# First attention of a two-layer gated cross-attention kernel: a new order of the steps in a slot, and the power of the sums of squares taken unit by unit

### What is the reference?

```python
def _L0_xattn_ref(hidden_states, encoder_hidden_states, Wq, Wk, Wv, Wo, gq, gk):
    def rmsnorm(x, g, eps=1e-5):
        var = jnp.mean(jnp.square(x), axis=-1, keepdims=True)
        return x * jax.lax.rsqrt(var + eps) * g
    q = (hidden_states @ Wq).reshape(B, Sq, H, D)
    k = (encoder_hidden_states @ Wk).reshape(B, Skv, H, D)
    v = (encoder_hidden_states @ Wv).reshape(B, Skv, H, D)
    q, k = rmsnorm(q, gq), rmsnorm(k, gk)
    scores = jnp.einsum('bqhd,bkhd->bhqk', q, k) * scale
    attn = jax.nn.softmax(scores, axis=-1)
    out = jnp.einsum('bhqk,bkhd->bqhd', attn, v)
    return out.reshape(B, Sq, H * D) @ Wo
...
x = x + jnp.tanh(g_xattn[0]) * _L0_xattn_ref(_layernorm(x, axis=-1), ctx_1024, ...)
x = x + jnp.tanh(g_ffn[0]) * _L0_ffn_ref(_layernorm(x, axis=-1), ...)
```

### What does the change do?

The order list of the first attention is rewritten. K, its copy (Kc), its squares (Kq) and its sums (Kr), as well as Q, its transposes (TQ), squares and sums, are issued one slot earlier, so five key tiles are kept and not four, and the list begins at slot -8. Within a slot the steps stand in another order: the query copy (Qc) and the split of the transposed probabilities (Th, Tl) move from the slot's end to its beginning or middle, the exponential (EX) to its end; GpSimd now has Rp, KH, Tl, RT, where it had Rp, RT (every second slot), KH, Tl. RT takes 8 values per partition for one unit in every slot (for the unit one later than KH's) and not 16 for two units in every second slot. SyncE sends both pairs before it fetches either. The loads, the weights and the layer-norm steps are shifted to fit, and the tanh of the gates gets a step of its own.

```diff
--- before.py
+++ after.py
@@ -403,13 +403,16 @@
 DRAINED = {"Qc": "Q", "RL": "RT", "PL": "RK"}
 
 
+KEYS = 5
+
+
 def first_order():
 
 
     opening = """
-        WK0 CT0 CT1 LNA0 K0 Kc0 Kq0 K1 Kc1 Kr0 Kq1 LNB0 K2 Kc2 Kr1 Kq2 WQ0 K3 Kc3 Kr2 Kq3 X0 X1 Kr3 GN0"""
-    lead = {-7: "WK1", -6: "WQ1", -5: "VT0 VT1", -4: "VT2 VT3 CN0", -3: "VO0", -2: "WK2 VO1", -1: "WQ2 VO2", 0: "VO3", 1: "WK3 VO4", 2: "WQ3 VO5", 3: "VO6", 4: "VO7"}
-    norm = {0: "LA0", 1: "LA1", 2: "LA2", 3: "LA3", 4: "LM0", 5: "LB0", 6: "LB1", 7: "LB2", 8: "LB3 CT0", 10: "CT1"}
+        WK0 CT0 CT1 LNA0 K0 Kc0 Kq0 K1 Kc1 Kr0 Kq1 LNB0 K2 Kc2 Kr1 Kq2 X0 X1 K3 Kc3 Kr2 Kq3 WQ0 Kr3 GN0"""
+    lead = {-8: "WK1", -7: "WQ1", -6: "VT0 VT1", -5: "VT2 VT3 CN0", -4: "VO0", -3: "WK2 VO1", -2: "WQ2 VO2", -1: "VO3", 0: "VO4", 1: "WK3 VO5", 2: "WQ3 VO6", 3: "VO7", 10: "GT0"}
+    norm = {0: "LA0", 1: "LA1", 2: "LA2", 3: "LA3 LM0", 4: "LB0", 5: "LB1", 6: "LB2", 7: "LB3 CT0", 8: "CT1"}
     order = []
 
     def words(text, group=0):
@@ -425,41 +428,43 @@
         else:
             words(word)
     fed = 0
-    for v in range(-7, U + LAG):
+    for v in range(-8, U + LAG):
         s = v + 2 - LAG
-        if 0 <= v < U - H and v % H == 9:
-            words("X0 X1", v // H + 1)
         unit(v + 2, "S")
-        unit(v + 6, "TQ", "Qq")
+        unit(v + 3, "Qc")
+        unit(s + 1, "Th")
+        unit(v + 7, "TQ")
         unit(v, "R", "Rp")
         if v < U:
             unit(v - 1, "TV")
         unit(v + 3, "KT")
         unit(v + 2, "Sm")
+        unit(v + 7, "Qq")
+        if 0 <= v < U - H and v % H == 8:
+            words("X0 X1", v // H + 1)
+        unit(v + 4, "KH")
+        unit(s, "C")
+        unit(s + 1, "Tl")
+        if v + 7 > 3:
+            unit(v + 7, "K")
+        unit(v + 3, "KTc")
+        if v + 6 > 3:
+            unit(v + 6, "Kr")
+        unit(v + 7, "Qr")
+        unit(v + 5, "RT")
+        unit(s, "Ch", "Cl")
+        unit(s - 1, "W")
+        if s > 1 and s % H in (1, 15):
+            words("E0" if s % H == 15 else "E1", s // H - (s % H == 1))
         unit(v + 1, "EX")
-        unit(s, "C")
-        if v + 6 > 3:
-            unit(v + 6, "K")
-        if v + 5 > 3:
-            unit(v + 5, "Kr")
-        unit(v + 6, "Qr")
-        if v % 2 == 0:
-            unit(v + 4, "RT")
-        unit(v + 4, "KH")
+        if v + 7 > 3:
+            unit(v + 7, "Kc", "Kq")
+        if 0 <= s < U - H and s % H == 15:
+            words("CN0", s // H + 1)
+        unit(v + 8, "Q")
         words(lead.get(v, ""))
-        unit(s - 1, "W")
         if 0 <= v < U - H:
             words(norm.get(v % H, ""), v // H + 1)
-        if s >= 0 and (s % H, s // H) in ((15, s // H), (1, s // H)) and s > 1:
-            words("E0" if s % H == 15 else "E1", s // H - (s % H == 1))
-        unit(s, "Ch", "Cl")
-        if 0 <= s < U - H and s % H == 15:
-            words("CN0", s // H + 1)
-        unit(v + 3, "KTc", "Qc")
-        if v + 6 > 3:
-            unit(v + 6, "Kc", "Kq")
-        unit(s + 1, "Th", "Tl")
-        unit(v + 7, "Q")
         if v == U - 1:
             unit(v, "TV")
         if s == U - 14:
@@ -501,7 +506,7 @@
         kt = sb("kt", [P, 2, QH * P])
         sb("gap_codes", [P, 32])
         xt = pair("xt", [P, KD, N])
-        k_raw = sb("k_raw", [P, 4, QH * P])
+        k_raw = sb("k_raw", [P, KEYS, QH * P])
         xn = sb("xn", [P, GB, D])
         q_sq, k_sq = sb("q_sq", [P, 2, QH, P + 1]), sb("k_sq", [P, 2, QH, P + 1])
         nmax, nbias, den, rden = (sb(n, [P, 2, QH]) for n in ("nmax", "nbias", "den", "rden"))
@@ -553,14 +558,17 @@
             def queries_of(t):
                 sp.dma_start(w["q_raw"][:, :, columns(t)], a["L0_xattn_Wq"].rearrange("(k p) n -> p k n", p=P)[:, :, columns(t)]).then_inc(sem(f"wq_loaded{t}"), 16)
 
-            def swap(p, made, source, via, sent, target, landed, free, taken):
+            def send(p, made, source, via, sent, landed):
                 s = p % 2
                 sp.wait_ge(sem(made), 2 * p + 2)
                 if p >= 2:
                     sp.wait_ge(sem(f"{landed}{s}"), 64 * (p // 2))
                 sp.dma_start(via[s], source[:, s, :, :, :].rearrange("p j u x -> p (j u x)")).then_inc(sem(sent), 16)
+
+            def fetch(p, via, sent, target, landed, free):
+                s = p % 2
                 if p >= 2:
-                    sp.wait_ge(sem(free), taken)
+                    sp.wait_ge(sem(free), 2 * p - 2)
                 sp.wait_ge(sem(sent), 16 * (p + 1))
                 rows = via[s].rearrange("(i r) (j x) -> j r i x", i=4, j=4)
                 for j in range(4):
@@ -576,29 +584,32 @@
             queries_of(1)
             sp.dma_start(w["v_raw"][:, :], a["L0_xattn_Wv"]).then_inc(sem("wv_loaded"), 16)
             sp.dma_start(w["o_raw"][:, :, :], a["L0_xattn_Wo"].rearrange("(h d) e -> d h e", d=P)).then_inc(sem("wo_loaded"), 16)
-            for v in range(-5, U + 1):
-                if v % 2:
-                    p = (v + 5) // 2
-                    if p < U // 2:
-                        swap(p, "q_blocks_made", q_blocks, staged[1], "q_blocks_sent", q_turned, "q_landed", "q_copied", 2 * p - 2)
-                elif v >= 2:
-                    p = (v - 2) // 2
-                    swap(p, "blocks_made", blocks, staged[0], "blocks_sent", turned, "landed", "pt_ready", 2 * p - 2)
-                if v in (-5, -4):
-                    keys_of(v + 7)
-                    queries_of(v + 7)
-                if v in (-3, -2, -1):
-                    tokens(v + 4)
-                if v == 0:
+            for v in range(-6, U + 1, 2):
+                asked, ready = (v + 6) // 2, (v - 2) // 2
+                if asked < U // 2:
+                    send(asked, "q_blocks_made", q_blocks, staged[1], "q_blocks_sent", "q_landed")
+                if ready >= 0:
+                    send(ready, "blocks_made", blocks, staged[0], "blocks_sent", "landed")
+                if asked < U // 2:
+                    fetch(asked, staged[1], "q_blocks_sent", q_turned, "q_landed", "q_copied")
+                if ready >= 0:
+                    fetch(ready, staged[0], "blocks_sent", turned, "landed", "pt_ready")
+                if v in (-6, -4):
+                    keys_of(v // 2 + 5)
+                    queries_of(v // 2 + 5)
+                if v in (-2, 0, 2):
+                    tokens(v // 2 + 2)
+                if v == 4:
                     sp.dma_start(small[:, 0:2], a["g_xattn"].partition_broadcast(P)).then_inc(sem("small_loaded"), 16)
                     sp.dma_start(small[:, 2:4], a["g_ffn"].partition_broadcast(P)).then_inc(sem("small_loaded"), 16)
-                if v % H == 5 and v < 40:
+                if v % H == 4 and v < 40:
                     sp.wait_ge(sem("cn_ready"), v // H + 1)
                     load(v // H + 1)
-                if v in (53, 54, 55):
+                if v in (52, 54):
                     sp.wait_ge(filled["Q"], U - QH)
-                    packed.load_words(sp, v - 53, 0)
-                if v == 57:
+                    for m in range(2) if v == 52 else (2,):
+                        packed.load_words(sp, m, 0)
+                if v == 56:
                     sp.wait_ge(filled["Q"], U)
                     packed.load_scales(sp)
             for t in range(4, NF0 // P, 4):
@@ -663,7 +674,7 @@
                 elif name == "KT":
                     pe.wait_ge(sem("kh_ready"), n + 1)
                     for h in range(QH):
-                        last = nc.tensor.transpose(bank[:, h * P:(h + 1) * P], k_raw[:, n % 4, h * P:(h + 1) * P], core.ident[:, :])
+                        last = nc.tensor.transpose(bank[:, h * P:(h + 1) * P], k_raw[:, n % KEYS, h * P:(h + 1) * P], core.ident[:, :])
                 elif name == "S":
                     pe.wait_ge(sem("q_copied"), n + 1)
                     pe.wait_ge(sem("kt_copied"), n + 1)
@@ -718,9 +729,9 @@
                 elif name == "VO":
                     act.wait_ge(filled["VO"], i + 1)
                     nc.scalar.activation(flat(w["vo"][0][:, 2 * i:2 * i + 2, :]), bank[:, :], ACT.Copy).then_inc(sem("vo_hi"), 1)
-                    if i == 7:
-                        act.wait_ge(sem("small_loaded"), 32)
-                        nc.scalar.activation(core.gates[:, :], small[:, 0:4], ACT.Tanh).then_inc(sem("gates_made"), 1)
+                elif name == "GT":
+                    act.wait_ge(sem("small_loaded"), 32)
+                    nc.scalar.activation(core.gates[:, :], small[:, 0:4], ACT.Tanh).then_inc(sem("gates_made"), 1)
                 elif name == "Qq":
                     act.wait_ge(sem("q_blocks_made"), n + 1)
                     if n >= 2:
@@ -730,7 +741,7 @@
                     act.wait_ge(sem("k_copied"), n + 1)
                     if n >= 2:
                         act.wait_ge(sem("k_summed"), n - 1)
```

(28 more changed lines are left out.)

### Where does the old version spend its time?

The page is one execution under the profiler, slowest core; times in us unless marked ns, Lnnn a source line. Parts: engine busy times, 40 slices in busy tenths (PEclk is TensorE's granted clock), DMA queues, the critical chain, the costliest instruction groups (busy, mean ns, idle before and its releaser), DMA issues. The chain is left out here.

```text
span 1304.2 us, 23034 instructions
## 1 busy us (share of the span) xinstructions
PE 1192.6 (91%) x7395; PEld 1049.4 (80%) x7395; DVE 882.5 (68%) x2372; ACT 741.9 (57%) x2053; POOL 615.0 (47%) x560
## 2 busy tenths in 40 slices
PE   5778988988888879999999989999999998999998
PEld 3657877777777768888888879898899987888987
DVE  5686787778778767744343335757677688788857
ACT  3686877787778753432232227765655654546642
POOL 1675775777677763300000000676667768223430
PEclk8999999999999899999999999999999999999999
DMA  5644544445345650099200000433334347413435
GB/s 193 202 158 137 181 143 165 156 161 170 130 162 170 183 155 1 1 323 321 102 0 1 1 9 9 141 127 122 114 114 138 125 137 243 119 46 98 126 89 188
DMA packets 135028, 168.34 MB, mean 129 GB/s; under 512 B 22297, under 2 KB 114978, under 8 KB 134530
## 3 DMA queue, kind: packets, MB, share of 16 engines
q1 hardware_dynamic: 131506, 157.58, 38.3%
q0 software_dynamic: 3408, 9.34, 2.0%
HBM read 87.15 MB, written 79.73 MB: 128 GB/s over the span
## 5 line engine op out<-in xcount | busy, mean ns | idle before, releaser
L97 PE MATMUL bank<-wvo_hi,pc_hi_a 128*128 128x256 f32 x512 | 145.0, 283 | 5.4 <-DVE pc_lo_a L1162 5.3
L1572 ACT ACTIVATE act_g_f<-bank 128x512 f32<-128x512 f32 x64 | 38.2, 598 | 191.3 <-PE bank L99 191.3
L99 PE MATMUL bank<-wvo_hi,pc_lo_a 128*128 128x256 f32 x512 | 144.2, 282 | 0.0
L98 PE MATMUL bank<-wvo_lo,pc_hi_a 128*128 128x256 f32 x512 | 144.1, 281 | 0.0
L1633 DVE TENSOR_TENSOR hid_f<-act_g_f,bank 128x512 f32<-128x512 f32 x64 | 44.0, 687 | 143.1 <-ACT act_g_f L1572 143.1
L139 POOL TENSOR_TENSOR rstd<-mv,half 128x4 f32<-128x4 f32 x12 | 12.2, 1020 | 248.5 <-DVE mv L134 248.5
L913 POOL TENSOR_TENSOR pt_lo_a<-turned_a,pt_hi_a 128x512 fp32r<-128x512 f32 x64 | 81.4, 1272 | 89.1 <-ACT pt_hi_a L759 89.0
L894 POOL TENSOR_TENSOR roots_a<-ss_a,half 128x16 f32<-128x16 f32 x32 | 92.8, 2901 | 44.3 <-issue 23.9
L752 ACT ACTIVATE probs_a<-bank,nbias_a,roots_a 128x128 f32<-128x128 f32 x256 | 113.5, 460 | 0.0
L97 PEld LDWEIGHTS bank<-wvo_hi,pc_hi_a 128*128 128x128 f32 x512 | 97.6, 191 | 14.3 <-DVE pc_lo_a L1162 8.8
L1102 ACT ACTIVATE probs_a<-probs_a,nmin_a 128x128 f32<-128x128 f32 x256 | 99.5, 392 | 5.7 <-DVE nmin_a L1146 5.3
(11 more groups left out here) (310 smaller groups left out, 4057.1 us busy)
## 6 DMA issues: line engine op xcount, KB each, us to landing
rows_in<-blank_f SPq DMA_DIRECT2D x8, 2193.0 KB, 20.9
staged_q<-q_blocks_a SPq DMA_DIRECT2D x32, 512.0 KB, 3.3
q_turned_a<-staged_q SPq DMA_DIRECT2D x128, 128.0 KB, 2.7
staged_p<-blocks_a SPq DMA_DIRECT2D x32, 512.0 KB, 3.4
turned_a<-staged_p SPq DMA_DIRECT2D x128, 128.0 KB, 2.7
staged<-blocks_a SPq DMA_DIRECT2D x32, 512.0 KB, 2.6
turned_a<-staged SPq DMA_DIRECT2D x128, 128.0 KB, 2.9
xs_raw_f<-rows_in SPq DMA_DIRECT2D x39, 129.0 KB
```

The lines of the kernel that those rows point to most:

```text
L97: nc.tensor.matmul(out, w[0], x[0], start=start, stop=False)
L98: nc.tensor.matmul(out, w[0], x[1], start=False, stop=False)
L99: return nc.tensor.matmul(out, w[1], x[0], start=False, stop=stop)
```

### How fast was the old version?

| | |
|---|---|
| time, median of 3 runs (lowest to highest) | 1304.96 us (1304.4 to 1305.35) |
| the profiled execution: its time / its span | 1305.93 us / 1304.2 us |
| PE (TensorE matmul) busy | 1192.6 us, 91% of the span |
| DVE (VectorE) busy | 882.5 us, 68% |
| ACT (ScalarE) busy | 741.9 us, 57% |
| POOL (GpSimd) busy | 615.0 us, 47% |
| first and last start of a score matmul (S) of the first attention | 36.8 us and 459.7 us |

### Did it help?

Faster: a run takes 2.9% less time than it did.

The changed kernel takes 1267.2 us (1265.14 to 1269.4), the kernel before 1305.15 us in the same comparison (1304.4 to 1306.23). The ratio is 0.9709, with a 95% interval of 0.9691 to 0.9727: 38 us faster.

The account below looks back on a forecast made before the run. TensorE was taken to set the pace, with idle time in four waits. A net 0.5 us for 64 units, 32 us, less about 3 us at the start, gave 29 us: likeliest 1276 us, range 1260 to 1294.

Parts of the forecast that it names:

- TensorE sets the pace, and its idle time is the prize: First attention, steady part: TensorE, busy 34.9 and 36.3 of 40 us, sets the pace; 0.84 us of each 6.67 us unit is idle.
- Both waits for GpSimd go, 0.5 us a unit: TensorE's 23.8 us of waits for the probabilities' low half and the scaled keys nearly all go, gaining 0.5 us per unit.
- A third of the 11.6 us of waits for ScalarE's copy of the transposed keys and for the squares of Q comes back: TensorE's waits where extra transposes enter the list: a third of 11.6 us returns, 0.1 us per unit.
- 8 values take 1.64 us: GpSimd's halved power takes about 1.64 us, costing 0.19 us more per unit on an engine now off the path.
- New waits of 0.1 us a unit: A denser pace makes new waits, as ScalarE and VectorE are busy 30 to 32 of 40 us: 0.1 us per unit.
- 3 us for the extra slot at the start: Start of the list: the extra slot costs about 3 us, taken off the 32 us gain.
- The other side, the late exponential holding up the scores: Exponential near ScalarE's slot end delays the next scores, 0.1 us per unit net, giving 1314 us; chance of slower 0.07.
- The steady term: Net gain per unit in the first attention: 0.5 us for 64 units, 32 us.

### Why was the prediction right, and which terms were off?

The main cause of the 38 us is that both waits of TensorE for GpSimd went at once: for the low half of the split probabilities and for the scaled keys, 13.0 and 10.8 us between 120 and 400 us before, none after. It shows in the smallest edit that gives as much: with both halves of the split moved ahead in the slot and the power taken for 8 values in every slot, and nothing else changed, the kernel before took 1265.5 us, where the full change took 1267.2 us. The other moves of the change nearly cancel out: from first to last score they gain 10.3 us more (378.0 us against 388.3 us), and they lose 9.1 us ahead of the first score. With the start's weight steps put ahead of the query projection they give 8 us over the two small edits (1257.3 us). The earlier key projection and the fifth key tile are no part of any of it: with both undone in that last version it took 1254.1 us.

- **TensorE sets the pace, and its idle time is the prize: right.** TensorE was idle for 36.4 of the 280 us and is now idle for 10.0.
- **Both waits for GpSimd go, 0.5 us a unit: right**, 23.8 us to nothing. The reason that I gave (the power last, the split a slot ahead) is half of what the runs show. Putting the split back in the changed kernel costs 30 us (1297.0 us), so it is needed. But I had the split late as the last of GpSimd's slot, and the traces show GpSimd idle ahead of 25 of 41 splits, 57.2 us in all, until ScalarE had made the high half, which stood last in ScalarE's slot; what had to move ahead there was ScalarE's half. The power must be out of the key scaling's way, but its size is not the point: with the 16-value power back in its new place the changed kernel took 1267.8 us, and in its old place, with the split ahead, the 8-value power is small enough. What I did not see is that neither edit is worth much alone in the old order, 8 us for the split and 12 us for the smaller power. With the split ahead and the 2.90 us power left in place, the wait for the scaled keys grew from 10.8 to 26.9 us; with the smaller power alone the wait for the split stayed (13.0 and 14.1 us).
- **A third of the 11.6 us of waits for ScalarE's copy of the transposed keys and for the squares of Q comes back: too little.** 4.8 us of such waits are left (0.6 + 4.0 + 0.2), so 59% came back. The copy stands ahead of the exponential on ScalarE now; 7.7 us of waits for it became 0.6.
- **8 values take 1.64 us: right**, 1.636 us measured. The 0.19 us more per unit on GpSimd cost nothing that shows (1267.8 us with the 16 values back).
- **New waits of 0.1 us a unit: right in size.** They are the context split and the exponential, 4.3 + 0.4 us over 47 units.
- **3 us for the extra slot at the start: wrong size.** The first score comes 9.0 us later. About half of that is the ring of banks: the weight products behind Q make K wait for Q's squares, 19.9 us in the first 120 us. With the weight steps ahead of Q the first score came only 4.2 us late, and the kernel took 1257.3 us, 10 us less. What the rest is was not isolated.
- **The other side, the late exponential holding up the scores: not so.** Scores wait for it 0.4 us between 120 and 400 us, and 6.0 us in the last slots. The early place is the bad one in this order: with the exponential ahead of the context's copy (Ch) on ScalarE the kernel took 1302.1 us, as ScalarE then idled 1.42 us a slot (0.71 in the changed kernel) until VectorE had made the key copy that the next squares need. In the old order, which has two other copies between those steps, the exponential stands ahead too and costs nothing of the kind (1265.5 us with the two small edits).

The sum was 32 - 3 = 29 us, the measured one 38 us, and that it comes so near is in part luck, as two errors have opposite signs. From first to last score the trace has 44.9 us and not 32, the start costs 9.0 us and not 3, and 4.9 us come after the last score, which the forecast left out: 40.8 us of the span. The end goes with the split: after the last score TensorE waited 7.8 us for it before and waits 3.4 us in the changed kernel. With the split alone moved ahead the kernel before is 2.6 us shorter there (841.9 us against 844.5 us), and with the split put back the changed kernel is 6.9 us longer (846.5 us against 839.6 us).

The steady term was low for reasons that the waits show in part. Idle time fell by 0.68 us a unit (0.89 to 0.21), where I had taken 0.5: the waits for GpSimd were 23.8 us over 41 units (I had counted 42), 0.58 us and not 0.5, and those for the copy of the transposed keys and the squares fell by 0.18 us and not 0.1. Busy time fell as well, from about 5.94 to 5.75 us a unit, which the forecast did not have. Matmuls overlap (two that start 0.24 us apart are shown 0.40 us long), and one behind a wait has nothing to overlap with; as an estimate, 48 waits before and 9 after, at 0.16 us each, make 0.16 us a unit of the 0.2.

### What carries over to other kernels?

Where two products of one in-order queue are each read at a fixed place in the next slot, price them together: freeing one alone leaves the other wait in force or makes it longer (8 and 12 us alone, 39 us together). When a queue is named as the one waited for, look at what that queue itself waited for: GpSimd idled 57.2 us for ScalarE ahead of the split. When a chain runs over two queues, keep work that waits for nothing between the chain's steps on each of them: exchanging two neighbours, so that nothing stood between, cost 35 us here. In a ring of banks, look up for each step whose bank it inherits, above all where extra steps enter the ring in one part of the list only.

### What did the runs show of the hardware that was not expected?

A VectorE multiply of two small SBUF tiles (128x4) lasts until the end of the GpSimd instruction beside it, if that is one of the 128x512 ones. In the changed kernel, VectorE first and GpSimd second:

```profile
246.17 0.83 DVE L854 TENSOR_TENSOR nbias_a<-nmax_a,roots_a 128x4 f32<-128x4 f32 x1
246.92 0.68 DVE L845 TENSOR_REDUCE ss_a<-k_sq_a 128x4 f32<-128x516 f32 x1
```

```profile
245.94 1.04 POOL L910 TENSOR_TENSOR k_raw_a<-k_raw_a,roots_a 128x512 f32<-128x512 f32 x1
246.94 1.29 POOL L924 TENSOR_TENSOR pt_lo_a<-turned_a,pt_hi_a 128x512 fp32r<-128x512 f32 x1
```

The multiply ends at 247.00 us, 0.02 us after GpSimd's first instruction (246.98 us). In the kernel with the two small edits it runs beside the 1.30 us split and ends 0.02 us after it as well (247.14 and 247.12 us). Its mean rose from 405 ns in the kernel before to 812 ns in the changed one, with 161 ns as the shortest in both. The reduction behind it, with one input, keeps its 0.68 us beside the next GpSimd instruction.

The multiplies do this throughout: between 120 and 400 us 45 of the 47 multiplies of the changed kernel, and all 46 of the kernel with the two small edits, end 0 to 0.04 us after a GpSimd instruction of 128x512. The Trainium skill, "SBUF — State Buffer", section "Who interferes with whom", says that a VectorE instruction with two SBUF inputs contends with a GpSimd instruction that reads SBUF, and that the port pair they share is an exclusive lock. Beside the 128x512 instructions the trace agrees. Beside the power, which reads SBUF as well, it does not: the seven multiplies that start while one runs in two of the traces (two in the kernel before, beside a power of 1.01 us, and five in the kernel before with the 8-value power alone) take 0.16 to 0.17 us. VectorE is busy for 38.26 of 40 us in the stretch of 240 to 280 us, a part of it such waiting, and TensorE still ran without a gap there. No run took the multiply away to price it.

TensorE's granted clock at the start differs between the kernels. In the first 120 us it was 0.94 before, with TensorE busy for 84.3 us, 0.89 in the changed kernel (83.8 us) and 0.96 with the weight steps ahead of Q (88.1 us). One place of the changed kernel where it was low:

```profile
35.41 0.80 PE L97 MATMUL bank<-wq_hi,xt_hi_a 128*128 128x512 f32 x1 [3.23 <-ACT q_sq_a L739]
36.01 0.63 PE L98 MATMUL bank<-wq_lo,xt_hi_a 128*128 128x512 f32 x1
36.43 0.63 PE L99 MATMUL bank<-wq_hi,xt_lo_a 128*128 128x512 f32 x1
...
43.05 0.40 PE L98 MATMUL bank<-wk_lo,ct_hi_a 128*128 128x512 f32 x1
43.29 0.40 PE L99 MATMUL bank<-wk_hi,ct_lo_a 128*128 128x512 f32 x1
```

After 3.23 us of idling, matmuls of 512 columns start 0.42 us apart, at a granted clock of 0.50 (35 to 40 us), the lower of the two levels (1.2 GHz). At 43 us they start 0.24 us apart, at a granted clock of 1.00 (42 to 46 us), the upper one (2.4 GHz). So the matmuls behind this wait were slower too; what that adds to the time was not separated from the waits. It is not so behind every wait there: behind those of 1.32 us (at 29.6 us) and 1.81 us (at 42.7 us) they start 0.23 and 0.24 us apart.
